# Attention heads of a language-model tower: value products last in TensorE's order of a unit, the maximum's row before the third transposed score product

### Which function is being tuned?

```python
h = A.T[x] @ B.T * 2                                   # (4, 512, 1024)
# attention: 8 heads of 16 channels, each row of 512 tokens for itself
scores = einsum('bhqd,bhkd->bhqk', q, k)               # 32 (batch row, head) pairs of 512 x 512
attn = softmax(scores, -1) / sqrt(128)
h = h + einsum('bhsl,bhlv->bhsv', attn, v) @ Wo.T + bo
# feed-forward, int4 weights with a scale for each group of 128 inputs
h = h + (silu(x @ Wg.T) * (x @ Wu.T)) @ Wd.T           # x: layer norm of h, 3584 inner
```

### What does the change do?

Within `head_slot` on PE, the block of value products moves from behind the second transposed score product to behind the fourth. The maximum's row then follows the second transposed score product directly. Nothing else is altered; every wait moves with its block.

```diff
                 scores_t(0)
                 scores(0)
                 scores_t(1)
-                if live(u, PV_LAG):
-
-                    g, k = (u - PV_LAG) // HG, (u - PV_LAG) % HG
-                    pe.wait_ge(ex_made, TB * (HG * (g + 1) - 1) + k + 1)
-                    if k == 0 and g:
-                        pe.wait_ge(oraw_made, g)
-                    elif k == 0:
-                        pe.wait_ge(v_made, NB)
-                    for j in range(HG):
-                        x = pe.matmul(bank(7)[VC * j:VC * (j + 1), :], vheads[:, k, g * HG + j, :],
-                                      exps(g * HG + j)[:, k, :], start=(k == 0), stop=(k == TB - 1))
-                    if k == TB - 1:
-                        x.then_inc(pv_ps, 1)
                 if live(u, 1):
...
                 scores_t(2)
                 scores(1)
                 scores_t(3)
+                if live(u, PV_LAG):
+
+                    g, k = (u - PV_LAG) // HG, (u - PV_LAG) % HG
+                    pe.wait_ge(ex_made, TB * (HG * (g + 1) - 1) + k + 1)
+                    if k == 0 and g:
+                        pe.wait_ge(oraw_made, g)
+                    elif k == 0:
+                        pe.wait_ge(v_made, NB)
+                    for j in range(HG):
+                        x = pe.matmul(bank(7)[VC * j:VC * (j + 1), :], vheads[:, k, g * HG + j, :],
+                                      exps(g * HG + j)[:, k, :], start=(k == 0), stop=(k == TB - 1))
+                    if k == TB - 1:
+                        x.then_inc(pv_ps, 1)
```

### Where does the old version spend its time?

One profiled execution on the slowest core, in us unless ns is written; L12 is line 12 of the kernel. 1 busy time (PEld: TensorE's weight loads), 2 busy tenths in 40 slices (PEclk: granted clock), 3 DMA queues, 4 the chain that ended last, 5 costly groups with the idle time before them and its releaser, 6 DMA issues.

```text
span 1462.2 us, 20821 instructions
## 1 busy us (share of the span) xinstructions
PE 1391.8 (95%) x6571; PEld 631.5 (43%) x6571; DVE 973.3 (67%) x1456; ACT 1098.8 (75%) x1197; POOL 373.0 (26%) x493
## 2 busy tenths in 40 slices
PE   5698888899999999999999999999999999999997
PEld 3233244344444444444444444444444444444445
DVE  6677557166676667666766677666766676667766
ACT  2477858777877787778777877787777877787773
POOL 6311011121222122212222222212221222122218
PEclk7589999899999999999999999999999999999998
DMA  4570023201110111111100111011101111112136
GB/s 119 118 132 1 1 87 130 87 30 44 43 44 14 43 43 43 34 38 43 43 30 28 43 43 43 29 43 43 43 14 43 43 43 32 40 43 79 80 115 231
DMA packets 35826, 82.02 MB, mean 56 GB/s; under 512 B 6018, under 2 KB 16579, under 8 KB 35792
## 3 DMA queue, kind: packets, MB, share of 16 engines
q1 hardware_dynamic: 35280, 81.45, 17.8%
q0 software_dynamic: 512, 0.13, 0.1%
HBM read 61.37 MB, written 19.92 MB: 56 GB/s over the span
## 4 chain that ended last, share of the span: by engine, by line
PE 87%; ACT 6%; POOL 3%; DVE 2%; issue 2%; DMA 0%; ACTq 0%; POOLq 0%; SPq 0%; DVEq 0%
PE banks L1337 26%; PE banks L1338 26%; PE banks L1324 26%; PE banks L1217 2%; PE banks L1198 2%; PE banks L1187 1%; ACT sums L723 1%; PE banks L1280 1%; POOL wreg L589 1%; ACT xT L668 1%; ACT hres L713 1%; POOL xT L589 1%; ACT hres L665 1%; PE banks L1229 1%; POOL sums L589 1%
## 5 line engine op out<-in xcount | busy, mean ns | idle before, releaser
L1038 DVE SCALAR_TENSOR_TENSOR hres<-banks,cur,hres 128x512 f32<-128x512 f32 x864 | 630.6, 748 | 320.8 <-PE banks L1324 319.7
L1337 PE MATMUL banks<-xT,wreg 128*128 128x512 f16 x1792 | 680.9, 380 | 3.7 <-DVE xT L992 1.4
L1338 PE MATMUL banks<-xT,wreg 128*128 128x512 f16 x1792 | 680.6, 380 | 0.0
L683 ACT ACTIVATE banks<-banks,cur 128x1024 f32<-128x1024 f32 x392 | 426.6, 1088 | 160.0 <-PE banks L1338 159.4
L1324 PE MATMUL banks<-zT,wreg 128*128 128x512 f16 x1792 | 533.8, 380 | 0.0
L686 ACT ACTIVATE banks<-banks,cur 128x1024 f32<-128x1024 f32 x392 | 426.6, 1088 | 80.0 <-PE banks L1338 79.6
L1337 PEld LDWEIGHTS banks<-xT,wreg 128*128 128x128 f16 x1792 | 175.2, 98 | 228.5 <-DVE sums L1054 9.9
L1324 PEld LDWEIGHTS banks<-zT,wreg 128*128 128x128 f16 x1792 | 175.5, 98 | 206.5
L1338 PEld LDWEIGHTS banks<-xT,wreg 128*128 128x128 f16 x1792 | 175.6, 98 | 205.8 <-issue 1.5
L537 POOL CAST zT<-sums 128x512 f16<-128x512 f32 x112 | 68.5, 612 | 723.7 <-DVE sums L1054 723.7
L539 POOL TENSOR_TENSOR zT<-sums,zT 128x512 f16<-128x512 f32 x112 | 129.7, 1158 | 9.0
(11 more groups left out here) (151 smaller groups left out, 618.9 us busy)
## 6 DMA issues: line engine op xcount, KB each, us to landing
qst<-gu_q SPq DMA_DIRECT2D x56, 512.0 KB, 3.3
qst<-dn_q SPq DMA_DIRECT2D x28, 512.0 KB, 4.5
hkeep<-hres SPq DMA_DIRECT2D x16, 512.0 KB, 2.6
xT<-qkd SPq DMA_DIRECT2D x36, 128.0 KB, 5.7
xT<-hkeep SPq DMA_DIRECT2D x8, 512.0 KB, 7.5
out<-xT SPq DMA_DIRECT2D x16, 256.0 KB, 3.2
qkd<-hres SPq DMA_DIRECT2D x8, 384.0 KB, 3.0
wreg<-hkeep SPq DMA_DIRECT2D x5, 512.0 KB, 7.0
```

The costliest lines, as they stand in the source:

```text
L683: act.activation(bank(0, 2), bank(0, 2), ACT.Copy, scale=cur[:, a, k:k + 1])\
L1038: dve.scalar_tensor_tensor(out=av, in0=ps, scalar=sc, in1=av, op0=ALU.mult, op1=ALU.add)\
L1337: pe.matmul(bank(2 * m + h), w, xT[:, 2 * p + h, k, 0, :], start=(k == 0), stop=False, skip_group_check=k > 0)
L1338: pe.matmul(bank(2 * m + h), w, xT[:, 2 * p + h, k, 1, :], start=False, stop=True, skip_group_check=k > 0)\
```

### How long did it take before?

| what | us |
|---|---|
| measured, median of 3 | 1464.92 |
| profiled execution, its own time | 1464.16 |
| its span | 1462.2 |
| 140 to 160 us (heads): PE busy | 18.74 |
| the same: ACT busy | 15.91 |
| the same: DVE busy | 14.45 |
| the same: POOL busy | 2.19 |

### Faster or slower?

The kernel needs nearly the same time, 0.26% less.

The kernel after takes 1460.40 us (median of 8 runs, 1458.13 to 1462.39) against 1464.75 us for the kernel before (median of 8 runs beside it); the ratio is 0.9974, 95% interval 0.9963 to 0.9985. By the medians that is 4.35 us or 0.30% less, by the ratio 3.8 us or 0.26%. The profiled execution took 1460.39 us, its span is 1458.6 us; that of before took 1464.16 us, so the two traces are 3.77 us apart. The last group's result is written at 185.25 us instead of 188.98, and what follows takes 1273.35 us instead of 1273.22: the traces part in the heads, and what follows is the same in both.

A forecast was written before the change was run, and what follows sets the result against it. The prediction took the 3.33 us loop through VectorE and GpSimd to bound ordinary slots; 20 x 0.31 + 6 x 0.05 = 6.5 us off 1464.9 gave 1458.4 us, range 1454.5 to 1462.3.

The forecast's parts named there:

- That the value products lie on the chain, 1.00 us a slot, and leave it.: In a heads slot, 1.00 us of value products leave the chain to where TensorE waits for ScalarE; alone, 3.64 becomes 2.64 us.
- That another loop then binds, so that only a part of 1.00 us is saved.: In an ordinary heads slot, three other bounds exceed 2.64 us; the longest, 3.33 us, leaves a saving of 0.31 us.
- the loop through VectorE and GpSimd with 3.33 us: From maximum's row over second half of scores, reduction and GpSimd's parts to next row: 0.54, 2.69 and about 0.1 us.
- the price of the hand-over: Time from GpSimd's last instruction to the maximum's row's weight load, 0.30 us, counted within the loop's 2.69 us.
- the 0.1 us between them: Between weight load and matmul of the maximum's row, about 0.1 us, added to reach the loop's 3.33 us.
- 3.02 us of ScalarE's work: ScalarE's work and short gaps in a heads slot: 3.64 us less 0.62 us of idle time, as one bound.
- The estimate of 3.1 us for TensorE's packed work: TensorE's work in a heads slot with its waits taken out, estimated at about 3.1 us, as one bound.
- not 0.31: Saving of an ordinary heads slot, 0.31 us, claimed for 20 of slots 6 to 31.
- That slots with output transposes save 0.05 us.: In one slot of four the next maximum's row waits for VectorE to empty bank 6; 6 slots save 0.05 us each.
- That the sum is 6.5 us.: Over slots 6 to 31, 20 x 0.31 + 6 x 0.05 = 6.5 us saved; the drain gives or takes some tenths.
- The rival that was named,: Late value products delay the next transposed product and ScalarE's result copy; exponentials slip 0.1 us in 26 slots: 1467.5 us; slower, chance 0.04.

### Why was the prediction right in its direction and range, and where its steps missed?

**The main cause.** The change makes the kernel 4.35 us faster by the medians (1464.75 to 1460.40 us) and 3.8 us by the ratio (0.9974) because it takes the value products out of the chain that set the length of a slot of the heads: first transposed product, value products, maximum's row (TensorE's transposed row maxima), ScalarE's copy of it and an exponential, next slot's first transposed product. They now fill time in which TensorE had waited for ScalarE, 0.42 us before a slot's first transposed product; ScalarE's 0.62 us of idle time before the copy is gone. An ordinary slot falls from 3.64 to 3.26 us, and seventeen of them bring 6.48 us. It is the place behind all score products that pays: with the value products directly behind the maximum's row, so that the row still went ahead of them, the kernel took 1473.0 us, and a slot 3.84 us, because they then delayed the second half of the scores and with it VectorE's reduction, GpSimd's parts and the next row. No place between these two was run.

**That the value products lie on the chain, 1.00 us a slot, and leave it.** Right.

**That another loop then binds, so that only a part of 1.00 us is saved.** Right in kind, and wrong in which one. The forecast named the loop through VectorE and GpSimd with 3.33 us. In fact TensorE's own work binds, at 3.26 us: its chain has no wait in it, and GpSimd's parts are ready 0.32 us before TensorE uses them. With the value products of three slots of four gathered in the fourth the kernel took 1466.61 us, and the slots relieved of them fell at once to 2.99 us. There ScalarE has no idle time: its copy and four exponentials of some 0.6 us each fill the slot, as the forecast's 3.02 us of ScalarE's work had it. The loop through VectorE and GpSimd is no longer than that, save in two slots of 3.31 us, where GpSimd's first instruction took 0.51 us instead of 0.19 beside a table instruction on VectorE. Two terms of it were mis-sized. In the old trace the weight load of the maximum's row began 0.30 us after GpSimd's last instruction, and all of that was taken as the price of the hand-over; in the kernel with the value products directly behind the row, which did wait for GpSimd, it was 0.04 us. The load had stood in TensorE's order behind the value products. And in the traces of the new order the row's first load and matmul start within 0.03 us of each other, so the 0.1 us between them was not there. The estimate of 3.1 us for TensorE's packed work was 0.16 too low. An ordinary slot therefore saves 0.38 us, not 0.31.

The Trainium skill, "TensorE: Matmul & The Clock Gate", Part 2, says that TensorE can pull weight loads ahead of running matmuls while the matmuls stay in order. The old trace agrees: that load is shown at 155.22 us, among the value products, and the row's matmuls at 155.65. A load's start is then no measure of when its data came.

**That slots with output transposes save 0.05 us.** Wrong: they lose 0.21 us each (five took 18.26 us before, 19.33 after). The step that failed was to look only at when VectorE empties the bank. Before, TensorE's waits of 3.64 - 3.26 = 0.38 us a slot hid most of the transposes' 0.59 us; once TensorE is the bound, they are paid in full, 3.84 us against 3.26. With the transposes put ahead of the value products the slots took 3.97 to 4.17 us, since TensorE then waited for ScalarE to copy the maximum's row out of the same bank.

**That the sum is 6.5 us.** The measured 1460.40 us is inside the range, 1454.5 to 1462.3, but the gain is 2 us short of the centre. The two misses above nearly cancel, by luck: 20 x 0.38 - 6 x 0.21 = 6.3 us. What is left lies in three places. First, the one slot that waits for VectorE's 2.94 us reciprocal and the table work about it took 5.46 us instead of 5.05; it was counted as a slot that gains. In the old order value products had filled part of that wait, and 0.50 us were left ahead of the row; now TensorE waits 1.49 us there in one piece. Second, in the trace of the new order the granted clock fell to the lower level, 1.2 GHz, behind that wait, from about 114.8 to 118.2 us, and the next slot took 4.84 us where 3.26 is usual: 1.58 us. With the reciprocal cut into seven parts, in slots 14 to 20, neither is there, and the two orders stand at 1461.94 and 1455.05 us, 6.9 us apart by the medians and 6.3 by the ratios. The traces show 1.80 us of this widening; the rest is within the spread of the timed executions. Third, at the start the clock rose to 2.4 GHz at 84.1 us instead of 80.9, and slots 6 and 7 together took 0.20 us longer, where a gain had been counted; with the rise at 80.1 us, in a kernel with the same order up to there, they took 8.47 us instead of 10.20.

**What may not be the order's doing.** Neither of the two clock effects follows from the change every time. The same wait of 1.49 us was followed by no fall when only the value products of slot 6 stood at their old place, and the rise moved among kernels whose work on TensorE is the same through slot 6: four with the new order up to there had it at 80.1, 84.1, 84.8 and 85.2 us, three with the old order at 80.9, 81.0 and 83.0. Whether the new order makes a late rise more likely stays open. So the 1.58 us and the late rise are known for the execution that was profiled only, and the wait is at most one condition of the fall. The profiled execution's mean granted clock is 0.968; of the eight timed ones the two quickest, 1458.13 and 1458.36 us, have 0.974 and the other six 0.968 to 0.970, so part of the spread goes with the clock, at places in the execution that aren't known. The wait of 1.49 us, which makes that slot 0.41 us longer than before, is in both traces with the value products last and the reciprocal in one piece, and the 0.21 us of the transposes in all three with the value products last.

The Trainium skill, "TensorE: Matmul & The Clock Gate", Part 1, says that the number of matmuls that run at the lower level at a kernel's start varies from run to run of one kernel. The traces here agree as far as they go: with the same work in the same order up to there, the clock rose in one at 80.1 us and in the others at 84.1 to 85.2.

**The rival that was named,** exponentials that slip by 0.1 us a slot, did not come: a slot is shorter, not longer. ScalarE's copy no longer waits. A slot's first exponential now does, by 0.34 or 0.44 us in the ordinary slots that were read, as the value products stand ahead of the transposed product that it needs; TensorE, which is the bound, loses nothing by that.

### What carries over to other kernels?

Work of an in-order engine that nobody waits for soon may be best placed behind all products that start another engine's chain, not only behind the first of them; the kernel with it three products earlier was slower than with none moved (1473.0 against 1464.2 us). Before such a move add up the engine's own work a turn, as it is the floor, and count what was hidden in its waits until then: this floor was 3.26 us in ordinary slots and 3.84 in those with transposes. Look also for a place where the moved work had filled a longer wait, as in the slot with the 2.94 us reciprocal. A gap between a producer's end and a weight load is an upper bound of the hand-over; take the price from a turn in which the load did wait (0.30 against 0.04 us here).

### What did the runs show of the hardware?

- The hand-over from GpSimd to TensorE's weight load was 0.04 us where TensorE waited for it (146.31 to 146.35 us in the kernel with the value products behind the row); in the kernel before it read 0.30 us, in a stretch in which TensorE still had value products to do.
- A wait of 1.36 to 1.49 us in TensorE at the same point of four kernels' heads went in two of them with a stretch at 1.2 GHz that began in it or 0.8 us behind it (some 3.4 us long in the kernel after), and in the other two with none. The same code through slot 6 reached 2.4 GHz at 80.1 us in one execution and at 84.1 in another. A difference of 1 to 2 us between two traces can be that alone.
- GpSimd's cast took 0.51 us instead of 0.19 in slots in which VectorE ran a table instruction of 0.61 us beside it (100.36 us in the kernel with gathered steps). That the one slows the other was not tested by a run.
- At 2.4 GHz the eight instructions of a value step, four groups of 32 columns, took 1.00 us in the chain, and at 1.2 GHz 1.87.
